# An attention block on eight cores: where TensorE's filler products stand before the second half's statistics, how the last two pairs are ordered, and how the score matrix goes into the mixing step

**Profiler page.** One profiled execution on the slowest core, in us unless ns is written; L12 is line 12 of the kernel. 1 busy time (PEld: TensorE's weight loads), 2 busy tenths in 40 slices (PEclk: granted clock), 3 DMA queues, 4 the chain that ended last, 5 costly groups with the idle time before them and its releaser, 6 DMA issues.

```text
span 379.6 us, 10000 instructions; the slowest of 8 cores (377.8 to 379.6 us)
## 1 busy us (share of the span) xinstructions
PE 329.3 (87%) x3960; PEld 213.4 (56%) x3960; DVE 312.5 (82%) x703; ACT 291.2 (77%) x581; POOL 244.2 (64%) x269
## 2 busy tenths in 40 slices
PE   3402248999999999999999999989999999999993
PEld 3301113445455455454554554547899999999982
DVE  0789885899889889889888898886898889889885
ACT  1025795689998998989899875532899999999994
POOL 1524487279877886877778766540276667666794
PEclk9955565999999999999999999999999999999999
DMA  7999995165565455554555555587499999999646
GB/s 207 319 340 338 335 316 150 19 118 97 93 89 85 95 89 85 91 88 92 91 85 93 93 84 92 82 260 196 133 264 323 265 292 301 309 303 318 215 167 222
DMA packets 38814, 68.67 MB, mean 181 GB/s; under 512 B 2512, under 2 KB 19408, under 8 KB 37232
## 3 DMA queue, kind: packets, MB, share of 16 engines
q1 hardware_dynamic: 38720, 67.92, 69.2%
q0 software_dynamic: 48, 0.13, 0.1%
HBM read 51.13 MB, written 16.90 MB: 179 GB/s over the span
## 4 chain that ended last, share of the span: by engine, by line
PE 49%; ACT 24%; DMA 16%; DVE 6%; issue 4%; SPq 1%; POOL 0%; DVEq 0%; ACTq 0%; POOLq 0%
DMA x_image<-x_dram 14%; PE ps L1109 14%; PE ps L1111 13%; PE ps L1110 13%; ACT sq L874 11%; ACT kv L897 11%; PE ps L1136 5%; PE ps L1094 2%; ACT ostd L871 2%; DMA kvtab<-vrow_dram 2%; DVE orstd L639 2%; DVE obn L631 1%; DVE ssum L547 1%; DVE sq L626 0%; PE ps L1234 0%
## 5 line engine op out<-in xcount | busy, mean ns | idle before, releaser
L1109 PE MATMUL ps<-wkv_hi,x_image 128*128 128x496 f16 x256 | 96.8, 378 | 6.4 <-POOL x_image L980 6.1
L1110 PE MATMUL ps<-wkv_lo,x_image 128*128 128x496 f16 x256 | 96.5, 377 | 0.0
L1111 PE MATMUL ps<-wkv_hi,x_image 128*128 128x496 f16 x256 | 96.3, 376 | 0.0
L523 DVE TENSOR_TENSOR kv<-ps,kvtab 128x992 f32<-128x992 f32 x63 | 74.9, 1190 | 22.9 <-PE ps L1111 21.8
L819 ACT ACTIVATE sq<-kv 128x992 f32<-128x992 f32 x63 | 65.0, 1031 | 24.4 <-DVE kv L523 22.8
L547 DVE TENSOR_REDUCE ssum<-sq 128x32 f32<-128x992 f32 x63 | 71.1, 1129 | 0.0
L1168 PE MATMUL ps<-sq,x_image 128*128 128x256 f16 x254 | 69.2, 273 | 0.0
L1167 PE MATMUL ps<-sq,x_image 128*128 128x256 f16 x254 | 69.2, 273 | 0.0
L1166 PE MATMUL ps<-sq,x_image 128*128 128x256 f16 x254 | 69.2, 272 | 0.0
L996 POOL TENSOR_TENSOR kv<-kv,factor 128x512 f32<-128x512 f32 x63 | 66.0, 1048 | 4.9
L1002 POOL TENSOR_TENSOR x_image<-x_image,kv 128x1024 f32<-128x1024 f32 x22 | 51.8, 2357 | 21.7 <-ACT kv L897 21.3
(11 more groups left out here) (156 smaller groups left out, 466.2 us busy)
## 6 DMA issues: line engine op xcount, KB each, us to landing
x_image<-x_dram SPq DMA_DIRECT2D x31, 512.0 KB, 7.5
kvtab<-vrow_dram SPq DMA_DIRECT2D x64, 248.0 KB, 5.7
x_image<-x_dram SPq DMA_DIRECT2D x12, 1024.0 KB, 19.1
y_dram<-x_image SPq DMA_DIRECT2D x22, 512.0 KB, 6.1
kv<-x_dram SPq DMA_DIRECT2D x4, 512.0 KB, 6.8
y_dram<-kv SPq DMA_DIRECT2D x4, 512.0 KB, 5.3
kvtab<-x_dram SPq DMA_DIRECT2D x3, 512.0 KB, 5.1
y_dram<-kvtab SPq DMA_DIRECT2D x3, 512.0 KB, 4.9
```

The lines of the kernel that those rows point to most:

```text
L523: dve.tensor_tensor(kept_places(kv[q][:]), heads(kv_ps[p % KVPS]), heads(kvtab[p % TABR][:, :, 0:KV]), ALU.add).then_inc(kv_evac, 1)
L1109: pe.matmul(out, hi(c, g)[:, px], wkv_hi[:, c, :], start=c == 0, stop=False)
L1110: pe.matmul(out, hi(c, g)[:, px], wkv_lo[:, c, :], start=False, stop=False)
L1111: return pe.matmul(out, lo(c, g)[:, px], wkv_hi[:, c, :], start=False, stop=c == CH - 1)
```

**Timings so far.**

| | before |
|---|---|
| time, median of 3 runs | 382.04 us (381.98 to 382.64) |
| the profiled execution's own time | 381.69 us |
| its span on the slowest core (all cores 377.8 to 379.6) | 379.6 us |
| PE busy | 329.3 us, 87% |
| DVE busy | 312.5 us, 82% |
| ACT busy | 291.2 us, 77% |
| POOL busy | 244.2 us, 64% |
| chain that ended last, by engine | PE 49%, ACT 24%, DMA 16%, DVE 6%, issue 4% |

**Task.**

```python
# x: (8, 256, 128, 128) f32; per image n = 16384 pixels (tokens) of c = 256 channels, 8 heads of d_k = 32
g = group_norm(x, groups=32)                      # per image, over 8 channels x 128 x 128
xs = tokens(g)                                    # (n, c)
q = proj(xs + pos, Wq, bq); k = proj(xs + pos, Wk, bk); v = proj(xs, Wv, bv)
k = layer_norm(k) * gK + bK                       # over the 32 of each head
v = layer_norm(v) * gV + bV
scores = einsum("bhnd,bhne->bhde", k, v) / n      # one 32 x 32 matrix for each head
out = 2 * einsum("bhnd,bhde->bhne", q, scores)
y = x + layer_norm(out) * g_ln + b_ln             # over the 256 channels
```

**Patch.** Seven things change together. (1) Of the second half's statistics, 26 groups are aggregated ahead, not 28. (2) The 17 filler products that waited for 28 of the 32 groups and then ran in one block become 7 lots of 3, each released by every second statistic from the 19th group on. (3) The first products of the second half wait for the high part alone, group 1 is split by halves over three engines, and ScalarE normalises group 2. (4) In the last two pairs VectorE's order is changed, and pair 63 goes through evacuation, square, sum, deviation, inverse and scaling one tile of 128 pixels after the other. (5) The multiplication by the mask becomes a copy, one half on VectorE, one on ScalarE, and so does the copy of its product; the mask leaves the constants. (6) The first output group starts with its tiles 0 and 2 together, the products with the low matrix last. (7) Fewer filler products stand around the last scores: 5 for 8 and 1 for 2.

Lines that only carry the new numbers or counters are left out of the diff, and of long functions that are replaced only the first line is shown as removed; above they are whole.

```diff
...
-FIRST_PART = 28
+FIRST_PART = (28, 26)
+WARM = range(18, 32, 2)
...
-KEPT, NKEPT = _columns([("wqt", C), ("pos", P), ("cols", 9 * CH), ("unit", P + 1), ("blk8", P), ("mask", P)])
+KEPT, NKEPT = _columns([("wqt", C), ("pos", P), ("cols", 9 * CH), ("unit", P + 1), ("blk8", P)])
...
-s_masked = sq[1][:, 0:CH * P].rearrange("p (j d) -> p j d", j=CH)
+s_copied = sq[1][:, 0:CH * P].rearrange("p (j d) -> p j d", j=CH)
...
-sv_ps = ps[:, 3, 0:CH * (P + 1)].rearrange("p (j d) -> p j d", j=CH)
+sv_ps = [ps[:, i, 0:P + 1] for i in (3, 1)]
...
-    def first_low():
...
+    def low(g, px, ready, done):
+        dve.wait_ge(ready, g + 1)
+        dve.tensor_tensor(lo(1, g)[:, px], u1[g][:, px], hi(1, g)[:, px], ALU.subtract).then_inc(done, 1)
...
-    def evacuate_tiles(p):
+    def evacuate_tile(p, t, projected, n, done):
...
-        dve.wait_ge(kv_proj, p + 1)
...
+        dve.wait_ge(projected, n)
+        if t == 0:
+            dve.wait_ge(tab_loaded[p % TABR], (p // TABR + 1) * 16)
+            dve.wait_ge(scored, p - KVR + 1)
+        dve.tensor_tensor(kept_places(kv[q][:, t:t + 1, :]), heads(kv_ps[p % KVPS][:, t:t + 1, :]),
+                          heads(kvtab[p % TABR][:, t:t + 1, 0:KV]), ALU.add).then_inc(done, 1)
+    def sum_tile(p, t, ready, n, done):
...
-        for t, ready, n in ((0, tile_squared, 1), (1, squared, p + 1)):
...
+        dve.wait_ge(ready, n)
+        dve.tensor_reduce(ssum[:, p % KVR, t * S:(t + 1) * S],
+                          squares(p)[:, 2 * C * t:2 * C * (t + 1)].rearrange("p (h d) -> p h d", d=DK)[:, :, 0:NR],
+                          AX.X, ALU.add).then_inc(done, 1)
...
-    def last_inverse(p):
...
+    def scale_last_tile(p, t, ready, n):
+        dve.wait_ge(ready, n)
+        std = kv[p % KVR][:, t, :].rearrange("p (a h d) -> p a h d", a=2, d=DK)[:, :, :, NR]
+        keys, values = last_rstd_ps[:, t, :], rstd_of(p, 1)[:, t, :]
+        dve.reciprocal(keys, std[:, 0])
+        dve.reciprocal(values, std[:, 1]).then_inc(last_inverse, 1)
+        dve.wait_ge(last_inverse, t + 1)
+        factors = last_factor_ps[:, t, :]
+        dve.tensor_tensor(factors, keys, values, ALU.mult).then_inc(last_factor, 1)
+        dve.wait_ge(last_factor, t + 1)
+        v = kv[p % KVR][:, t, C:2 * C].rearrange("p (h d) -> p h d", d=DK)
+        dve.tensor_tensor(v, v, factors.unsqueeze(2).broadcast_to([P, HEADS, DK]), ALU.mult).then_inc(last_scaled, 1)
...
     def last_pairs():
...
+        sum_squares(p - 1)
+        inverse(p - 2)
...
-        inverse(p - 2)
-        sum_squares(p - 1)
-        evacuate_tiles(p + 1)
+        evacuate_tile(p + 1, 0, tile_proj, 1, tile_evac)
...
+        evacuate_tile(p + 1, 1, kv_proj, PAIRS, kv_evac)
...
-        sum_tiles(p + 1)
+        sum_tile(p + 1, 0, tile_squared, 1, tile_summed)
...
-        last_inverse(p + 1)
-        scale_last_v(p + 1)
+        sum_tile(p + 1, 1, squared, PAIRS, summed)
+        scale_last_tile(p + 1, 0, tile_std, 1)
+        scale_last_tile(p + 1, 1, std_ready, PAIRS)
...
     def mix():
...
-        for j in range(CH):
-            ins = dve.tensor_tensor(s_masked[:, j, :], s_ps[j], param("mask"), ALU.mult)
-        ins.then_inc(mix_dve, 1)
+        dve.tensor_copy(s_copied[:, 0, :], s_ps[0]).then_inc(mix_dve, 1)
...
-        dve.tensor_copy(sprime, sv_ps).then_inc(mix_dve, 1)
+        dve.tensor_copy(sprime[:, 0, :], sv_ps[0]).then_inc(mix_dve, 1)
...
-            dve.wait_ge(mix_pe, m + 2)
+            dve.wait_ge(mix_pe, m + 3)
...
-    first_low()
-    normalise(1)
-    normalise(2)
+    dve.wait_ge(u1_ready, 1)
+    low(0, first_pair, hi1_first, lo1_first)
+    low(0, second_pair, hi1_ready, lo1_ready)
+    normalise(1, first_pair, u1_first)
+    normalise(1, second_pair)
+    dve.wait_ge(u1_ready, 2)
+    low(1, first_pair, hi1_first, lo1_first)
...
-    def first_high():
+    def high_by_halves(g):
...
-            act.wait_ge(ready, 1)
-            act.copy(hi(1, 0)[:, px], u1[0][:, px]).then_inc(done, 1)
+            act.wait_ge(ready, g + 1)
+            act.copy(hi(1, g)[:, px], u1[g][:, px]).then_inc(done, 1)
...
-    def square_tiles(p):
...
+    def square_tile(p, t, ready, n, done):
+        act.wait_ge(ready, n)
+        if t == 0:
+            act.wait_ge(summed, p - 2)
+        act.activation(squares(p)[:, 2 * C * t:2 * C * (t + 1)].rearrange("p (h d) -> p h d", d=DK)[:, :, 0:NR],
+                       kv[p % KVR][:, t, :].rearrange("p (h d) -> p h d", d=DK)[:, :, 0:NR],
+                       ACT.Square).then_inc(done, 1)
+    def tile_deviation(p, t, ready, n, done):
+        S = 2 * HEADS
+        act.wait_ge(ready, n)
+        act.activation(kv[p % KVR][:, t, :].rearrange("p (h d) -> p h d", d=DK)[:, :, NR],
+                       ssum[:, p % KVR, t * S:(t + 1) * S], ACT.Sqrt, bias=eps[:, 1:2], scale=1.0 / DK
+                       ).then_inc(done, 1)
...
+        if g == GROUPS - 1:
+            kv_std(p - 1)
+            square(p)
+            square_tile(p + 1, 0, tile_evac, 1, tile_squared)
+            square_tile(p + 1, 1, kv_evac, PAIRS, squared)
+            kv_std(p)
+            tile_deviation(p + 1, 0, tile_summed, 1, tile_std)
+            tile_deviation(p + 1, 1, summed, PAIRS, std_ready)
+            return
...
-        if g < GROUPS - 1:
-            square(p + 1)
+        square(p + 1)
...
-        if g == GROUPS - 1:
-            square_tiles(p + 1)
...
-        if g == GROUPS - 1:
-            kv_std(p + 1)
...
     def high_mix():
+        act.wait_ge(scored, PAIRS)
+        act.copy(s_copied[:, 1, :], s_ps[1]).then_inc(copied_act, 1)
+        act.wait_ge(mix_pe, 2)
+        act.copy(sprime[:, 1, :], sv_ps[1]).then_inc(copied_act, 1)
...
-    first_high()
-    high_second(1)
+    high_by_halves(0)
+    high_by_halves(1)
+    act.wait_ge(gn_dve, 2 * 7 - 1)
+    normalise_second(2)
...
-    low_second(1)
+    pool.wait_ge(hi1_ready, 2)
+    pool.tensor_tensor(lo(1, 1)[:, second_pair], u1[1][:, second_pair], hi(1, 1)[:, second_pair], ALU.subtract
+                       ).then_inc(lo1_ready, 1)
...
-    def project(p, t, c):
+    def project(p, t, c, low_follows=False):
...
+        if low_follows:
+            pe.wait_ge(lo1_first, 1)
...
     def project_pair(p):
...
+        if p % 2 == 0 or p == KVPS:
...
+            if t == 0 and p == PAIRS - 1:
+                mm.then_inc(tile_proj, 1)
...
+    def first_projections():
+        tiles = [(t, slice(t * W, (t + 1) * W)) for t in (0, 2)]
+        for c in range(CH):
+            pe.wait_ge(mix_act, c + 1)
+            for t, px in tiles:
+                pe.matmul(o_ps[0][:, t, :], hi(c, 0)[:, px], m_hi[:, c, :], start=c == 0, stop=False)
+                pe.matmul(o_ps[0][:, t, :], lo(c, 0)[:, px], m_hi[:, c, :], start=False, stop=False)
+        for c in range(CH):
+            pe.wait_ge(mix_parts, c + 1)
+            for t, px in tiles:
+                pe.matmul(o_ps[0][:, t, :], hi(c, 0)[:, px], m_lo[:, c, :], start=False, stop=c == CH - 1)
     def project_out(g):
...
-        for t in range(GTILES):
+        if g == 0:
+            first_projections()
+        for t in range(GTILES) if g > 0 else (1, 3):
...
-            if g == 0 and t == 0:
...
-    pe.wait_ge(stats_done, 2 * GROUPS - 4)
-    keep_clock(17, 5)
+    for g in WARM:
+        pe.wait_ge(stats_done, GROUPS + g + 1)
+        keep_clock(3, 5)
...
-    pe.wait_ge(lo1_first, 1)
...
-        if p >= 1:
-            pe.wait_ge(lo1_ready, p)
+        if p == 0:
+            pe.wait_ge(hi1_first, 1)
+        elif p == 1:
+            pe.wait_ge(lo1_ready, 1)
+        else:
+            pe.wait_ge(lo1_first, 2)
...
-            mm = project(p, t, 1)
+            mm = project(p, t, 1, p == 0 and t == 0)
...
-            keep_clock(8, (0, 2, 6)[(PAIRS - 3) % KVPS])
+            keep_clock(5, (0, 2, 6)[(PAIRS - 3) % KVPS])
...
-    keep_clock(2, 7)
+    keep_clock(1, 7)
...
-    for j in range(CH):
-        mm = pe.matmul(sv_ps[:, j, :], s_masked[:, j, :], lv[:, j, :], start=True, stop=True)
-    mm.then_inc(mix_pe, 1)
+    pe.matmul(sv_ps[0], s_copied[:, 0, :], lv[:, 0, :], start=True, stop=True).then_inc(mix_pe, 1)
+    pe.wait_ge(copied_act, 1)
+    pe.matmul(sv_ps[1], s_copied[:, 1, :], lv[:, 1, :], start=True, stop=True).then_inc(mix_pe, 1)
+    def mix_matrix(m, j):
+        st = wql[:, j, m * P:(m + 1) * P] if m < 2 else bql[:, j, :]
+        return pe.matmul(m_ps[m][:, j, 0:P + 1], st, sprime[:, j, :], start=True, stop=True)
...
-    for m in range(3):
...
+    for m in range(2):
+        mix_matrix(m, 0)
+    pe.wait_ge(copied_act, 2)
+    for m in range(2):
+        mix_matrix(m, 1).then_inc(mix_pe, 1)
+    mix_matrix(2, 0)
+    mix_matrix(2, 1).then_inc(mix_pe, 1)
```

More of the change, by code:

```diff
@@ L301, in build @@
         tile_squared = sem("tile_squared")
+        tile_proj = sem("tile_proj")
+        tile_summed = sem("tile_summed")
+        tile_std = sem("tile_std")
+        last_inverse = sem("last_inverse")
+        copied_act = sem("copied_act")
         squared = sem("squared")
```

(66 more changed lines are left out.)

**Forecast.** A block of filler products was taken to bound the kernel where the change acts first. Terms 3.5 + 0.5 + 0.6 + 0.5 = 5.1 us gave 376.9 us from 382.0; with 0.3 us for contention 377.2 us, range 375.4 to 380.0.

**Effect.** The kernel now needs 0.79% less time.

| | before | after |
|---|---|---|
| time, median | 382.01 us | 379.18 us |
| ratio, 95% interval | | 0.9921 (0.9901 to 0.9940) |
| span of the slowest core in the profile | 379.6 us (core 7) | 376.8 us (core 2) |
| spans of all cores | 377.8 to 379.6 us | 374.0 to 376.8 us |
| chain that ended last | PE 49%, ACT 24%, DMA 16%, DVE 6% | PE 51%, ACT 24%, DMA 14%, DVE 5% |

The account below looks back on a forecast made before the run.

Parts of the forecast that it names:

- the main cause: Second half's statistics: 17 filler products in one block start the mean's first product 3.0 us late; lots gain 2.8 us.
- the mix: Tail, after the last scores: copies split over two engines let one half's copy run under PE's other product, 0.6 us.
- the front: Up to the second half's first projection: fillers 2.8 us, aggregating at 26 0.3 us, starting on the high part 0.4 us; 3.5 us.
- the stage up to the last scores: Tail, last pairs: pair 63's second-tile sum goes behind pair 62's inverse, as pair 62's scaling released the last scores; 0.5 us.
- the output stage: First output group: fewer stalls on the low matrix and part of the 0.55 us wait before the second addition, 0.5 us.
- The strongest counter-case of the prediction: At the second half's mean: gapped lots leave the clock at 0.50, some 30 products slow; with tail fall 383.0 us; slower 0.03.
- a second fall at the thinner fillers of the tail: Tail: another clock fall, which with some 30 slow products at the mean gives back the whole 5.1 us and more, 383.0 us.

**Why the prediction was right, and where its terms were off.**

The forecast was 377.2 us in a range of 375.4 to 380.0 us, faster with 0.92; 379.18 us was measured, 2.8 us faster where 4.8 us was said. The direction and the main cause held: the 17 filler products in one block had held up the product for the second half's mean, by 2.85 us on the slowest core. Of the smaller terms some were too large. Two costs were missing, a VectorE instruction that waits for GpSimd and a stop of TensorE for instructions, and a third, a fall of the clock at the mix, had been given no share. On the core that ended last (core 7 before, core 2 after) the gains were, against what was said: the front 3.3 us for 3.5, the stage up to the last scores 0.35 for 0.5, the mix a loss of 0.9 where a gain of 0.6 was said, the output stage 0.1 for 0.5.

**The main cause held.** The step was: 17 filler products in one block stand in TensorE's queue ahead of the product for the second half's mean, and hold it up by 3.0 us. On the slowest core the mean waited from 62.31 to 65.16 us, and after the change 0.13 us. With only that block put back into the changed kernel, it took 382.91 us. Two other kernels with the lots ran on the same chip, one with more fillers around the last scores and one with 48 unused products ahead, and took 380.57 and 380.79 us. So the block costs 2.1 to 2.3 us of a gain of about 3, and at the first projection, on the median core, 2.1 us. On the core that ended last the first projection came 3.33 us earlier; the span was 2.8 us shorter, as 0.5 us was lost again behind it.

**The front's 3.5 us was right for one core, not for all.** The block was read from the slowest core alone, where it ran at the low clock longest. Over the eight cores the first projection had stood at 66.70 to 68.53 us, by the moment at which the granted clock rose in the block; after, it stood at 64.73 to 66.12 us. The median core gained 2.6 us, the slowest 3.3 us. The three parts of the 3.3 us: the wait fell by 2.7 us (2.8 was said). The mean was ready 0.6 us earlier, where 0.3 us was said for aggregating 26 groups; with the lots alone it was ready at 62.39 us at the median, with the 26 groups too at 62.47 us, and twice in the whole change at 61.59 and 62.09 us, so this is not shown to be the 26 groups' doing. And from the sum to the first projection nothing was gained, 3.39 us for 3.37 us, where 0.4 us was said for starting on the high part. That 0.4 us is real: with the block put back, and all else as changed, this way took 2.97 to 2.98 us on all eight cores, and before the change 3.37 to 3.38 us. In the changed kernel a new cost took it away: VectorE's `gshift`, one small instruction between the sum and the first projection, took 0.26 to 0.99 us for 0.16 us, since the sums now came while GpSimd was still at work.

**The lots alone gave little, and the clock was low on five of their cores.** With the lots alone the kernel gained 0.7 us, with the 26 groups too 1.7 us (ratios 0.9978 and 0.9960, on two chips; the intervals, 0.15% to either side, overlap), and beside the latter the whole change 2.8 us. At 28 groups the 0.9 us of aggregation fell between the last lots, TensorE paused for 1.3 us there, and on five of eight cores the clock stood at 0.60 or less during the sums; with 26 groups the same pause lies one lot further ahead, and this stood on five of forty. The strongest counter-case of the prediction, a low clock when the mean comes, is thus real: it takes up to 2.2 us on a core (5.63 us from the sum to the first projection, for 3.48 us where the clock was up). That the place of the aggregation is what keeps it rare rests on one profile with 28 groups. By the Trainium skill, "TensorE: Matmul & The Clock Gate", Part 1, a clock gate holds the array at one of two clocks by how busy it has been of late; the traces agree in that the falls at the sums and at the mix came behind pauses, from 1.00 to 0.50.

**The stage up to the last scores gave 0.8 to 1.2 us where nothing stopped it.** The step was: pair 62's scaling moves ahead, 0.5 us. From the first projection to the copy of the scores the stage took 186.7 us before, and 185.5 to 185.9 us after on four cores. On the other four it took 186.2 to 186.6 us, because the scores stopped in the middle of a tile for 0.75 to 1.16 us, waiting for a block of instructions; the longer the stop, the longer the stage. With 48 unused products put ahead, which moves the block's edge by 96 instructions, that stop was gone on all eight cores. The core that ended last kept 0.35 us. No run separates the new order of the last pairs from the other parts that act in this stage.

**The mix gave 0.5 us on seven cores, and cost 0.9 us on the one that ended last.** 0.6 us was forecast for the split copies; from the copy to the first output product it went from 3.43 to 2.92 us. On the core that ended last it was 4.37 us, at a granted clock of 0.50 from 254 to 256 us, 1.45 us more than on the others. The time lost by it is less: the next core, which had no fall but a stop of 0.99 us in the scores, ended 0.7 us earlier. When the changed kernel was profiled again no core fell there, and that execution took 377.93 us. The forecast named this fall ("a second fall at the thinner fillers of the tail") but gave it no share in the likeliest case. It came on 3 of 32 cores with the thinner fillers, in two of four profiles, so with eight cores and the time set by the slowest, about every second execution meets it (an estimate from these four). Whether the thinner fillers or the stop ahead of it let the clock fall stays open. With 8 and 2 fillers no core of the one profile of the otherwise unchanged kernel fell, though six had the stop, and the time was 0.2 to 0.3% lower, within overlapping intervals; but all three falls came right behind a stop, and none of the 18 cores without one fell.

**The first output group gave next to nothing.** 0.5 us was forecast from its stalls. VectorE's two additions do run without the 0.55 us between them, but the first starts 2.25 us after the first product, not 1.84 us, and the changed kernel now has two tiles side by side there; the rest of the kernel took 120.84 us for 120.99 us at the median of the cores, and 120.74 for 120.80 us on those that ended last.

**What to carry to other kernels.**

Fillers that keep TensorE's clock up are instructions in its queue: release them in small lots by the work that they accompany, so that nothing urgent stands behind a long block, and look at the granted clock on every core behind it, as a pause between the last lots may let it fall. Read such a stage on all cores, for the time is the slowest core's, and a loss that one core in ten meets stands in about every second execution of a kernel on eight, so it belongs in the forecast with that share. When an idle time ahead of a wait is taken away, look at what it had covered: here a block of instructions still loading, and a GpSimd instruction still running.

**What the hardware did that was not expected.**

**A stop for instructions in a stretch of tiny products.** The instruction queue moved 31 blocks for TensorE (16 KB each, so 256 instructions; 31 times 256 is 7936, and PE and PEld have 7920 in the profile's page). Core 1 of the kernel after, DMA queues of 247 to 248 us, and the timeline 3 us later:

```profile
q8 instruction: 1, 0.02, 11.1%
```

```profile
251.18 0.39 PE L1164 MATMUL ps<-kv 128*32 128x32 f32 x21 [1.16 <-issue]
```

The block landed at 249.68 us and PE went on 1.50 us later; over 15 such stops in three profiles this was 1.2 to 1.6 us. The stop came behind the 43rd product of the stretch; with three more fillers ahead of it behind the 40th, with four fewer behind the 47th, and with 48 more products ahead it was gone from the stretch: it stands at a fixed place in the instructions. The Trainium skill, "Runtime: NRT & Kernel Launch", section "Instruction fetch mechanics", says that instructions come in 16 KiB blocks of 256 and that crossing a boundary is "mostly hidden". The block's size agrees with the records; hidden it was not here, at up to 1.16 us in this kernel and 1.22 us with the three more fillers, in a stage on the path.

**VectorE waits for the end of a GpSimd instruction.** In the kernel after, on core 7:

```profile
59.73 4.50 POOL L1001 TENSOR_TENSOR x_image<-u,x_image 128x512 f16<-128x512 f32 x4
...
63.26 0.99 DVE L480 SCALAR_TENSOR_TENSOR gshift<-gmean,grstd 128x1 f32<-128x1 f32 x1
```

One element for each partition took 0.99 us, for 0.16 us in the kernel before, and ended at 64.25 us, 0.02 us after GpSimd's instruction; on all eight cores the two ends lie within 0.03 us of each other. The reciprocal right before it, with one input, took 0.16 us beside the same GpSimd instruction. The Trainium skill, "GPSIMD Engine Reference", section "Specifications", says that GpSimd shares its SBUF interfaces with VectorE, with contention for instructions that have two SBUF inputs; the trace agrees, and shows that such an instruction can wait until GpSimd's ends. In the kernel with only the lots and the 26 groups it took 1.24 us on one core: it started at 63.72 us, 0.11 us before the end of one GpSimd instruction, and ended with the next, at 64.96 us. A form with one tensor input was not tried.

**A third level of the granted clock, on one chip.** On the chip where the kernel before took 384.6 us, in all four profiles taken there, the granted clock of cores 4 to 7 stood at 0.81 for 15.1 us, starting between 75.7 and 78.4 us; on the other four it did so for at most 6 us. On core 5 of the kernel with the lots alone, windows of PE:

```profile
79.00:93.00 14.00, 14.00 (x178) 0.81 0.38 89
94.00:108.00 14.00, 14.00 (x249) 1.00 0.40 87
```

In that stretch the products of the projections start 0.254 us apart, and outside it 0.2096 us, as on all cores of the other two chips. TensorE was busy without a pause in both. The projection stage took 188.0 to 189.5 us on cores 4 to 7, stops of the scores included, for 186.7 us of the kernel before on the other chip. What lowered the clock stays open, and no profile on the other two chips shows it.
